# Own tiles later among the third products, and four of eight tiles of x3 turned by DMA transposes

### What does this kernel compute?

```python
x = _layernorm(x + _L2_gnn_ref(x, adj, ...))     # adj @ support: the "third products"; the result is x3
# _L3_gnn_ref(x, adj, W_q, b_q, W_k, b_k, W_v, b_v):
q = sent_embed @ W_q.T + b_q
k = sent_embed @ W_k.T + b_k
v = sent_embed @ W_v.T + b_v
z = (1.0 / math.sqrt(512)) * (q @ k.T)
spare_z = z * adj_tensor
spare_z = jnp.where(spare_z == 0.0, -10000.0, spare_z)
attn = jax.nn.softmax(spare_z, axis=1)
out = jax.nn.relu(attn @ v)
x = _layernorm(x + out)
```

### Which lines change?

The third products are done in the order 2, 3, 4, 5, own, own, 6, 7. The first four tiles (2, 3, 4, 5) are turned by DMA transposes on SyncE's queue, 256 KB each, from SBUF to SBUF, and not by TensorE and ScalarE. In SyncE's list they stand between the loads of the weights. The lists of ScalarE, VectorE and TensorE are put in another order to go with it. The diff, cut to its core:

```diff
--- before.py
+++ after.py
-    ORDER = (2, 3, 4, 0, 1, 5, 6, 7)
+    ORDER = (2, 3, 4, 5, 0, 1, 6, 7)
...
+    X_BY_DMA = 4
...
+            def x3_turned(n):
+
+                sp.wait_ge(S("x3_low"), n + 1)
+                t = ORDER[n]
+                sp.dma_start_transpose(xT[:, :, t * P:(t + 1) * P], x3[:, t].rearrange("p h d -> p (h d)"))\
+                    .then_inc(S("x_turned"), 16)
+
+            x3_turned(0)
             sp.wait_ge(S("w3_low"), 2)
             sp.dma_start(raw3, a["W_k"].rearrange("(k p) d -> p k d", p=P)).then_inc(S("raw3_in"), 16)
+            x3_turned(1)
+            x3_turned(2)
             sp.wait_ge(S("w3_low"), 4)
             sp.dma_start(raw3, a["W_vT"].rearrange("(k p) d -> p k d", p=P)).then_inc(S("raw3_in"), 16)
             sp.dma_start(bv_raw, a["b_v"]).then_inc(S("raw3_in"), 16)
+            x3_turned(3)
...
-                act.wait_ge(S("xT_psum"), n + 1)
+                act.wait_ge(S("xT_psum"), n - X_BY_DMA + 1)
...
             x3_high(0)
             weight_high(0, 0)
             weight_high(0, 1)
-            xT_out(0)
-            x3_high(1)
             turned(5, 0)
             turned(5, 1)
-            xT_out(1)
+            x3_high(1)
+            x3_high(2)
             weight_high(1, 0)
-            x3_high(2)
             weight_high(1, 1)
+            x3_high(3)
             turned(6, 0)
-            x3_high(3)
+            x3_high(4)
             turned(6, 1)
-            xT_out(2)
-            x3_high(4)
-            weight_high(2, 0)
-            xT_out(3)
+            x3_high(5)
             xT_out(4)
-            x3_high(5)
-            weight_high(2, 1)
+            xT_out(5)
             turned(7, 0)
             turned(7, 1)
             for n in range(K4):
                 high_of(q_pair, "q_sum", "q_high", n)
+            weight_high(2, 0)
             act.activation(bv[:, 0, :], bv_raw, ACT.Copy, scale=S64).then_inc(S("w3_high"), 1)
-            xT_out(5)
             x3_high(6)
+            weight_high(2, 1)
             for n in range(K4):
                 high_of(t_pair, "t_sum", "t_high", n)
             xT_out(6)
...
             x3_made(1)
             own_rows(0)
             x3_low(1)
+            x3_summed(2)
             own_rows(1)
+            x3_made(2)
             bias_pair()
+            x3_low(2)
+            own_rows(4)
             masked(0)
-            x3_summed(2)
-            own_rows(4)
+            x3_summed(3)
             weight_low(1, 0)
-            x3_made(2)
-            x3_summed(3)
-            x3_low(2)
+            x3_made(3)
             weight_low(1, 1)
-            x3_made(3)
-            own_rows(5)
             x3_low(3)
             x3_summed(4)
+            own_rows(5)
+            x3_made(4)
+            x3_low(4)
+            x3_summed(5)
             masked(1)
             masked(2)
-            x3_made(4)
-            x3_summed(5)
-            x3_low(4)
-            own_rows(6)
-            weight_low(2, 0)
             x3_made(5)
             x3_low(5)
-            weight_low(2, 1)
+            own_rows(6)
             q_out()
             own_rows(7)
             masked(3)
             x3_summed(6)
+            weight_low(2, 0)
             x3_made(6)
             value_bias_low()
             x3_low(6)
+            weight_low(2, 1)
             t_out()
...
             def turn_x(n):
                 pe.wait_ge(S("x3_low"), n + 1)
-                if n:
-                    pe.wait_ge(S("xT_made"), n)
+                if n > X_BY_DMA:
+                    pe.wait_ge(S("xT_made"), n - X_BY_DMA)
...
             def q_own():
-                pe.wait_ge(S("xT_made"), POS[1] + 1)
+                pe.wait_ge(S("xT_made"), POS[1] - X_BY_DMA + 1)
...
-                pe.wait_ge(S("h3_made"), POS[5] + 1)
+                pe.wait_ge(S("h3_made"), POS[1] + 1)
...
                 if n == 0:
-                    pe.wait_ge(S("xT_made"), POS[1] + 1)
+                    pe.wait_ge(S("x_turned"), 16 * X_BY_DMA)
                     pe.wait_ge(S("t_low"), K4)
                     pe.wait_ge(S("ci"), 1)
                     moving, to = (lambda row: xT[:, row, 0:4 * P]), psum[:, 4, :]
                 elif n == 1:
-                    pe.wait_ge(S("xT_made"), POS[5] + 1)
                     moving, to = (lambda row: xT[:, row, 4 * P:6 * P]), psum[:, 5, 0:2 * P]
                 elif n == 2:
...
             third(4, range(0, 12))
-            turn_x(0)
             turn_b(5, 0)
             third(4, range(12, 16))
             turn_b(5, 1)
-            turn_x(1)
+            third(5, range(0, 8))
+            third(5, range(8, 16))
             third_own(0)
+            turn_b(6, 0)
             third_own(1)
-            third(5, range(0, 8))
-            turn_b(6, 0)
-            third(5, range(8, 16))
             turn_b(6, 1)
-            turn_x(2)
             third(6, range(0, 4))
-            turn_x(3)
             third(6, range(4, 8))
             turn_x(4)
+            third(6, range(8, 10))
+            turn_x(5)
             turn_b(7, 0)
             turn_b(7, 1)
             q_own()
-            third(6, range(8, 12))
-            turn_x(5)
-            third(6, range(12, 16))
+            third(6, range(10, 16))
             t_own()
             third(7, range(0, 10))
```

More of the change, by code:

```diff
@@ L1776, in scores @@
                 elif h == 0:
-                    pe.wait_ge(S("xT_made"), POS[6] + 1)
+                    pe.wait_ge(S("xT_made"), POS[6] - X_BY_DMA + 1)
                     pe.wait_ge(S("scored"), 2)
@@ L1780, in scores @@
                 else:
-                    pe.wait_ge(S("xT_made"), CT)
+                    pe.wait_ge(S("xT_made"), CT - X_BY_DMA)
                     moving, to = (lambda row: xT[:, row, 7 * P:8 * P]), psum[:, last_pv_bank[1], P:2 * P]
@@ L1791, in turn_p_first @@
                 pe.wait_ge(S(("p_high", "p_low")[h]), 1)
-                pe.wait_ge(S("h3_made"), POS[(5, 6)[h]] + 1)
+                pe.wait_ge(S("h3_made"), POS[(1, 6)[h]] + 1)
                 for j in range(LT):
```

### What does the profiler show before the change?

The page is one execution under the profiler, slowest core; times in us unless marked ns, Lnnn a source line. Parts: engine busy times, 40 slices in busy tenths (PEclk is TensorE's granted clock), DMA queues, the critical chain, the costliest instruction groups (busy, mean ns, idle before and its releaser), DMA issues.

```text
span 366.0 us, 5506 instructions; the slowest of 8 cores (361.1 to 366.0 us)
## 1 busy us (share of the span) xinstructions
PE 348.5 (95%) x2047; PEld 175.4 (48%) x2047; DVE 267.7 (73%) x557; ACT 167.4 (46%) x225; POOL 80.6 (22%) x147
## 2 busy tenths in 40 slices
PE   7889999999999999999999999999999598999893
PEld 5534444444444434444444545544554345775542
DVE  0677855559988759799898899877743868664884
ACT  1666566624123552565455443223444446623430
POOL 6242322220000003222002410154136623000101
PEclk9999999999999999999999999999999999999998
DMA  5999999999953393668984381158766712000001
GB/s 124 326 344 329 336 340 328 319 290 394 351 184 90 125 327 128 178 167 235 251 257 119 103 280 59 59 162 234 236 155 223 219 49 105 3 2 0 0 3 58
DMA packets 21439, 68.55 MB, mean 187 GB/s; under 512 B 2826, under 2 KB 3618, under 8 KB 19108
## 3 DMA queue, kind: packets, MB, share of 16 engines
q1 hardware_dynamic: 17140, 57.71, 50.1%
q0 software_dynamic: 1824, 6.29, 6.6%
q10 hardware_dynamic: 2448, 4.20, 3.0%
HBM read 50.87 MB, written 17.32 MB: 186 GB/s over the span
## 4 chain that ended last, share of the span: by engine, by line
PE 65%; DMA 12%; DVE 10%; ACT 6%; issue 3%; POOL 3%; SPq 0%; DVEq 0%; POOLq 0%; ACTq 0%
PE psum L1550 33%; PE psum L1531 10%; DMA arena<-in_adj 8%; PE psum L1675 4%; PE psum L1497 4%; PE psum L1583 4%; DMA big<-in_W_k 2%; DMA v_scratch<-big 2%; PE psum L1734 1%; PE psum L1746 1%; PE psum L1785 1%; DVE arena L958 1%; ACT arena L662 1%; POOL small L601 1%; PE psum L1575 1%
## 5 line engine op out<-in xcount | busy, mean ns | idle before, releaser
L1550 PE MATMUL psum<-big 128*128 128x512 f16 x728 | 162.1, 379 | 0.8 <-DVE big L896 0.8
L1550 PEld LDWEIGHTS psum<-big 128*128 128x128 f16 x728 | 70.4, 98 | 83.2 <-DVE big L896 1.3
L1531 PE MATMUL psum<-big 128*128 128x512 f16 x196 | 44.7, 379 | 1.1 <-DVE big L871 1.0
L558 POOL TENSOR_SCALAR small<-small 128x1 f32<-128x1 f32 x16 | 9.9, 616 | 107.6 <-DVE small L1006 107.5
L1531 PEld LDWEIGHTS psum<-big 128*128 128x128 f16 x196 | 18.5, 98 | 25.9 <-DVE big L871 4.8
L1675 PE MATMUL psum<-big 128*128 128x512 f16 x128 | 29.3, 379 | 0.0
L653 ACT ACTIVATE big<-arena,small 128x512 f16<-128x512 f32 x16 | 11.4, 718 | 36.3 <-DVE arena L891 28.3
L871 DVE SCALAR_TENSOR_TENSOR big<-arena,small,big 128x512 f16<-128x512 f32 x16 | 12.0, 752 | 21.2 <-ACT big L647 21.2
L693 ACT ACTIVATE arena<-psum,small 128x512 f32<-128x512 f32 x15 | 10.3, 687 | 37.4 <-PE psum L1583 37.4
L660 ACT ACTIVATE arena<-arena,small 128x2048 f32<-128x2048 f32 (+15 forms) x16 | 19.1, 1192 | 9.5 <-DVE arena L958 9.5
L647 ACT ACTIVATE big<-arena,small 128x512 f16<-128x512 f32 x16 | 11.5, 722 | 23.6 <-POOL small L540 23.6
(11 more groups left out here) (302 smaller groups left out, 528.4 us busy)
## 6 DMA issues: line engine op xcount, KB each, us to landing
arena<-in_adj SPq DMA_DIRECT2D x12, 1024.0 KB, 12.2
b_scratch<-big SPq DMA_DIRECT2D x16, 512.0 KB, 16.5
arena<-in_x SPq DMA_DIRECT2D x16, 256.0 KB, 12.5
big<-in_adj SPq DMA_DIRECT2D x4, 1024.0 KB, 11.9
x_scratch<-arena ACTq DMA_DIRECT2D x16, 256.0 KB, 4.8
v_scratch<-big SPq DMA_DIRECT2D x16, 256.0 KB
arena<-in_adj SPq DMA_DIRECT2D x3, 512.0 KB, 7.8
arena<-row_scratch SPq DMA_DIRECT2D x1, 1024.0 KB, 15.6
```

Source lines behind the costliest of these rows:

```text
L1531: last = pe.matmul(psum[:, j, :], B[:, k, j * P:(j + 1) * P], v1[:, k, h, :], start=(k == 0 and h == 0), stop=(k == T - 1 and h == 1), ski ...
L1550: last = pe.matmul(psum[:, bank(s), :], B[:, k, i * P:(i + 1) * P], v[:, k, h, :], start=(k == first and h == 0), stop=(k == T - 1 and h = ...
```

### How fast was the old version?

| | |
|---|---|
| time, median of 3 runs | 368.26 us (367.73 to 369.39) |
| the profiled execution: its own time | 367.82 us |
| the profiled execution: span of the slowest core | 366.0 us (361.1 to 366.0 over the cores) |
| TensorE (matmul) busy | 348.5 us, 95% |
| VectorE busy | 267.7 us, 73% |
| ScalarE busy | 167.4 us, 46% |
| GpSimd busy | 80.6 us, 22% |
| chain that ended last | PE 65%, DMA 12%, DVE 10%, ACT 6% |

### What was predicted before the run?

TensorE nearly always busy, but the chain from W_k to the queries keeps most of the near 6 us from the end; 0.4 us before the queries plus 1.4 behind, about 2 us, gives 366.4 us, range 363.5 to 372.5.

### Did it help?

The kernel now needs 1.4% more time.

The change makes the kernel slower: 373.96 us (373.47 to 374.91, 6 runs) against 368.42 us for the kernel before (367.73 to 369.69, 6 runs), a ratio of 1.014 with a 95% interval of 1.0117 to 1.0164. That is 5.5 us in the wrong direction.

What follows compares the result with a forecast made beforehand.

Steps and rivals of the forecast that it cites:

- what is left of the gain is behind that point: After the queries start: two fewer k tiles of the third product save 0.9 us, one set of transposes 0.5 us.
- nearly out of the way: SyncE's queue: the first DMA transpose, issued at about 282, estimated 5 to 8 us, nearly done when W_k is issued at 286.1.
- The chain from W_k to the queries: From W_k's landing at 294.3 us through casts, low parts and own tiles; queries start at about 310.1, against 310.55 before.
- The two rounds of the own tiles: VectorE, GpSimd and ScalarE ahead of the queries: both own tiles' rounds, overlapped, take 9.3 us, last low part near 308.4.
- The rest, from the last low part to the queries: Between the last low part and the queries: transposes and the PSUM copy add 0.6 + 1.0 us.
- The gain of 2.8 + 1.0 us: TensorE's waits before x3's first transposes (2.8 us) and for gathered v3 rows (1.0 us) both go; most won't reach the end.
- The rival: Slow transposes hold the queue and delay W_k and the queries; 8 us gives about 374 us; slower by over 0.5%: 0.25.

### Why was the prediction wrong?

The forecast was 366.4 us, 2 us faster; measured were 374.0 us against 368.4, 5.5 us slower.

**The main cause.** The largest single cause that a run isolated, 2.2 to 3.1 of the 5.5 us by the ratios, is this: the new lists put the splitting of W_v and b_v into their fp16 halves ahead of the work that the scores wait for, though these halves are wanted only at the end of the kernel. On VectorE the low part of b_v waited for a cast of W_v on ScalarE, and x3's seventh tile and the scores' left operand (`t_out`) stood behind it; TensorE then waited 1.9 us before the first scores. With these low parts moved behind `t_out`, and nothing else, the kernel took 369.54 us, ratio 1.0079 to the kernel before instead of 1.014. With the DMA transposes out of W_k's way, the same move brought it from 371.11 us (1.0112) to 368.81 us (1.0029, interval 1.0003 to 1.0055, against 1.0073 to 1.015). From the end of the queries to the end of the kernel the move saves 2.2 us in the traces (50.9 to 48.7). The transposes' place beside W_k's load is the second part, 1.0 to 1.8 us, and about 1 us is left, which no run isolated.

**The step that failed: "what is left of the gain is behind that point", 0.9 + 0.5 us.** The prediction counted there only the TensorE work that was taken away, and did not follow the lists of VectorE and ScalarE past the queries, where the diff moves W_v's splitting. The product work that was to be saved was sized rightly: from the end of the queries to the end of the kernel it took 50.0 us before (55.4 - 5.4) and 48.7 with W_v's low parts moved behind (54.3 - 5.6), 1.3 us less where 1.4 had been forecast. With the lists as the change has them it took 50.9 (57.6 - 6.7). All are medians over the eight cores.

**W_k "nearly out of the way": wrong in size.** The forecast let the first transpose end about when W_k is issued, and took W_k's landing over from before. The load took 9.2 us in the median of the cores instead of 7.2, and 11.0 on the slowest one instead of 8.2. With all transposes behind W_v's load it took 7.3 us. The ratios put 1.0 us on this (1.014 to 1.0112), and 1.8 us where W_v's low parts were moved too (1.0079 to 1.0029); in both pairs the intervals overlap, so the size is less sure than that of the main cause. Besides the first transpose, the second, issued 2.7 us behind W_k on the slowest core, and the third after it ran beside the load; which of them did the most was not separated.

**The chain from W_k to the queries: mostly right.** Forecast were 15.8 us from landing to the start of the queries; on the slowest core it was 16.7 (298.2 to 314.9). The two rounds of the own tiles, forecast at 9.3 us, took 9.3 (from 302.06 to 311.39 between the starts of the low parts). The rest, from the last low part to the queries, was put at 1.6 us and took 2.9 (312.08 to 314.93): the second own tile's transposes took 1.0 us instead of 0.6, at a lower granted clock after TensorE had stood still, and the two sets of transposes of tile 7's adjacency, 1.9 us at that clock, stood between them and the queries in TensorE's list and ended later than the copy.

**What the forecast did not see: the second gate.** It took W_k as the only gate of the queries. Counted from the second set of transposes of tile 5's adjacency on TensorE (which comes about 0.4 us later in the kernel before, as one set of x3's transposes stands ahead of it only there), the queries began after 21.7 to 22.1 us on four cores before, and after 24.3 to 25.1 on the others. In the new order, with W_k's load back at 7.3 us in the median, they still began after 25.6 to 27.2 us, and with no DMA transpose at all (and the low parts moved) after 26.5 to 27.0. In the old order with three DMA transposes two cores began after 22.7 us, so the transposes do not set this floor. In the new order the own tiles come behind the whole product of tile 5 (7.4 us from that place to the first of them, 3.9 before), and their two rounds on VectorE, GpSimd and ScalarE start only then. The transposes of tile 5's adjacency and the first own product in the changed kernel, and then in the kernel before, slowest cores (start, duration, engine, line, operation):

```profile
286.53 0.61 PE L1649 MATMUL psum<-ident,arena 128*128 128x128 f16 x8
...
293.89 1.03 PE L1697 MATMUL psum<-big 128*128 128x512 f16 x4
```

```profile
285.45 0.61 PE L1640 MATMUL psum<-ident,arena 128*128 128x128 f16 x8
...
289.32 1.03 PE L1688 MATMUL psum<-big 128*128 128x512 f16 x4
```

So what was to fill TensorE's waits made the chain to the queries start later. This is read from the traces; no run changed the order of the products alone. The gain of 2.8 + 1.0 us, which was the slowest core's, turned up again, in the changed kernel on every core, as waits of 1.1 and 3.5 us before the own tiles are turned.

**The clock, not in the forecast.** After those waits the granted clock is down. The changed kernel, slowest core, and then the kernel before in the same stretches (columns: window, us, busy times of the engines with counts, granted clock, DMA share, GB/s):

```profile
310.00:315.00 5.00, 2.58 (x25) 2.62 (x26) 1.50 (x3) 3.08 (x4) 0.04 (x1) 0.60 0.00 0
315.00:320.00 5.00, 5.00 (x36) 3.95 (x34) 0.82 (x2) 1.62 (x3) 0.00 (x0) 0.72 0.00 0
```

```profile
310.00:315.00 5.00, 4.78 (x47) 4.16 (x45) 3.67 (x6) 4.57 (x7) 0.17 (x1) 1.00 0.02 3
315.00:320.00 5.00, 5.00 (x36) 3.00 (x35) 2.64 (x8) 2.26 (x4) 0.00 (x0) 1.00 0.01 2
```

A mean of 0.60 is a mix of the two levels, 1.2 and 2.4 GHz. TensorE had been idle from 308.9 to 312.4 us. The queries, 5.41 us at the full clock, took 6.83 on this core, and 5.8 to 7.0 over the eight; before, all took 5.4. This is 1.3 us of the median, and explains why TensorE shows more busy time with less work. By these rows the clock fell behind the waits, so it is counted with them and not as a cause beside them; in the kernel with no DMA transpose and the low parts moved, the queries took 5.4 us on five of eight cores.

**The rival was named, with a time that came true for another reason.** Named was that slow transposes push W_k back, 8 us of it giving about 374 us. The mechanism acted, at 2 to 3 us of W_k's load; 374 came about mostly through the lists.

**The DMA transposes themselves gain nothing.** With the order and the mended lists, all tiles turned by TensorE took 368.61 us (ratio 1.0022), four turned by DMA 368.81 us (1.0029). In the old order three DMA transposes cost 1.1% (371.13 us): W_k's load took 8.4 us in the median, and on the slowest core TensorE waited 6.0 us for the gathered v3 rows where it had waited 1.0, since it came to them sooner and they took 8.6 us from the last gather's issue instead of 6.9. What is still open is the last 0.2 to 0.3% over the kernel before. By the traces it is the later start of the queries and their lower clock against the shorter rest: the kernel's time is that of its slowest core, and against the 24.3 to 25.1 us of the four slower cores before, the queries began 0.5 us or more later (25.6 to 27.0). No run undid the order alone with sound lists and kept all else.

### What carries over to other kernels?

When a diff moves items in the in-order lists of several engines, follow every list to the point where its next consumer waits, and above all what moved ahead of it: work that is wanted late and waits for another engine holds up all that stands behind it. Taking work off a busy engine helps only where that engine sets the end; here the queries hung on a chain through four engines and a load, and putting a full product ahead of the tiles that feed it made the chain start later. Before adding DMA traffic, list the transfers that are waited for in the same stretch, on every queue: here W_k's load, on the same queue, took 2 us longer, and rows gathered on another queue landed later too.

### What did the hardware show beyond the forecast?

**The DMA transposes ran at about two thirds of the peak rate of a plain load, in packets under 512 B.** The changed page counts 4224 packets more under 512 B than the one before (7050 against 2826), 1056 for each 256 KB. Where they had the DMA engines to themselves, in the kernel with the transposes behind W_v's load, the rates were these (a core of it, 40 slices of 0.6 us from 296 us; the first hump is W_v, the second the four transposes):

```profile
GB/s 0 0 0 85 119 242 276 290 389 373 207 20 247 290 282 242 198 205 61 0 0 0 0 0 0 0 0 0 0 0 0 0 0 0 0 0 0 0 0 0
...
big<-arena SPq DMA_TRANSPOSE x4, 4.7
```

W_v reaches 373 to 389 GB/s, the transposes 198 to 290, and the median of the four lands 4.7 us behind its issue (4.7 to 5.3 over the cores; 8.8 us for the two that ran beside W_k on one core of the changed kernel). The Trainium skill, page "Advanced Engine Details and Errata", section "X-Bar Transpose (TRN2)", has transpose DMAs as fast as regular ones. This trace shows them at 244 GB/s in the mean of their six full slices, 63% of the peak of the plain load just ahead of them (389), and at most at 290, and the measurement decides. Issuing one also holds SyncE for 1.34 us, against 0.40 us for W_k:

```profile
283.00 1.34 SPq L499 DMA_TRANSPOSE big<-arena  x1
...
287.20 0.40 SPq L504 DMA_DIRECT2D big<-in_W_k  x1
```

**GpSimd's small operation took 1.03 us beside a large one of VectorE, and 0.22 us alone.** Both are the 128 x 1 addition in the deviation of tile 6 (L613), in the changed kernel and with W_v's low parts moved away from there, on the slowest cores:

```profile
326.57 1.19 DVE L1153 SCALAR_TENSOR_TENSOR big<-big 128x1024 f16<-128x1024 f32 x1
326.81 1.03 POOL L613 TENSOR_SCALAR small<-small 128x1 f32<-128x1 f32 x1 [16.77 <-DVE small L1015]
```

```profile
322.26 0.22 POOL L613 TENSOR_SCALAR small<-small 128x1 f32<-128x1 f32 x1 [15.81 <-DVE small L1015]
```

The 1.03 us ends right behind VectorE's 128 x 1024 operation with two SBUF inputs (326.57 + 1.19 = 327.76 us, GpSimd at 327.84). The Trainium skill, page "GPSIMD Engine Reference", section "Specifications", says that the two share their interfaces to SBUF and that VectorE's instructions with two SBUF inputs contend for them. The trace agrees: in tile 6's round the step took 1.03 us on all eight cores of the changed kernel and 0.22 us on all eight with W_v's low parts moved away. It added 0.8 us to the round.
